# Counting copied bank by bank, and a mean pass that works two groups ahead with six buffers

**Profiler page.** The page is one execution under the profiler, slowest core; times in us unless marked ns, Lnnn a source line. Parts: engine busy times, 40 slices in busy tenths (PEclk is TensorE's granted clock), DMA queues, the critical chain, the costliest instruction groups (busy, mean ns, idle before and its releaser), DMA issues. The chain is left out here.

```text
span 5760.1 us, 86696 instructions
## 1 busy us (share of the span) xinstructions
PE 4063.1 (71%) x18851; PEld 2698.4 (47%) x18851; DVE 3650.7 (63%) x12419; ACT 2576.4 (45%) x6179; POOL 3477.1 (60%) x3574
## 2 busy tenths in 40 slices
PE   5668886666775778777757777677787765666665
PEld 2356664553443656665623333356666652222222
DVE  6768873336887555555558888555555546766666
ACT  1235543335887222222247777412222215677777
POOL 0047770006776777777756666677777755666665
PEclk9999995558998898999989999889888887888887
DMA  3244444555665333333333333233333333333333
GB/s 86 95 119 149 153 136 112 125 122 122 151 149 125 99 103 102 104 103 103 100 84 104 104 103 104 82 101 103 102 101 101 103 85 95 96 109 104 109 107 94
DMA packets 635824, 626.52 MB, mean 109 GB/s; under 512 B 116723, under 2 KB 472540, under 8 KB 635744
## 3 DMA queue, kind: packets, MB, share of 16 engines
q1 hardware_dynamic: 492426, 341.32, 20.8%
q0 software_dynamic: 101120, 207.49, 15.1%
q10 hardware_dynamic: 42198, 76.82, 3.5%
HBM read 363.35 MB, written 261.97 MB: 109 GB/s over the span
## 5 line engine op out<-in xcount | busy, mean ns | idle before, releaser
L1553 POOL DMA_INDIRECT n_ag<-proj_rows,n_node_at x784 | 750.5, 957 | 575.0 <-issue 287.3
L624 POOL DMA_INDIRECT edge_rows<-s_rows,s_place x392 | 381.6, 973 | 476.2 <-issue 468.6
L1606 PE MATMUL banks<-n_h1T,w 128*128 128x512 f32 (+1 forms) x784 | 523.6, 804 | 165.7 <-ACT n_h1T L1647 165.7
L1295 POOL DMA_INDIRECT a_hd<-h,a_ix x392 | 395.2, 1008 | 129.8 <-issue 124.3
L1078 POOL DMA_INDIRECT z_mg<-mean_rows,z_node_at x392 | 385.6, 984 | 132.6 <-issue 124.0
L1295 POOL DMA_INDIRECT a_hd<-x,a_ix x392 | 387.0, 987 | 130.0 <-issue 124.8
L1295 POOL DMA_INDIRECT a_hs<-x,a_ix x392 | 375.6, 958 | 141.0 <-issue 107.3
L635 DVE TENSOR_TENSOR same<-slant,ages 128x512 f32<-128x512 f32 x294 | 203.6, 692 | 398.4 <-ACT ages L806 258.7
L1295 POOL DMA_INDIRECT a_hs<-h,a_ix x392 | 376.3, 960 | 125.7 <-issue 107.0
L1432 PE MATMUL banks<-ident,a_hs 128*128 128x128 f32 x784 | 153.6, 328 | 407.3 <-DMA a_hd<-h,a_ix 203.2
L1597 PE MATMUL banks<-ident,n_xh 128*128 128x128 f32 (+1 forms) x784 | 139.5, 305 | 423.6 <-ACT n_xh L1023 423.6
(11 more groups left out here) (212 smaller groups left out, 10885.7 us busy)
## 6 DMA issues: line engine op xcount, KB each, us to landing
attn_rows<-a_ar SPq DMA_DIRECT2D x196, 272.0 KB
proj_rows<-a_po SPq DMA_DIRECT2D x196, 256.0 KB
m_rows<-edge_rows SPq DMA_DIRECT2D x98, 262.0 KB
snap<-snapb SPq DMA_DIRECT2D x99, 256.0 KB
mean_rows<-m_mo SPq DMA_DIRECT2D x98, 258.0 KB, 3.4
s_past<-snap SPq DMA_DIRECT2D x98, 256.0 KB
s_rows<-in_edge_attr SPq DMA_DIRECT2D x97, 256.0 KB
z_xr<-in_x SPq DMA_DIRECT2D x97, 256.0 KB, 3.2
```

The lines of the kernel that those rows point to most:

```text
L624: pool.indirect_dma_start(edge_rows, bass.IndirectOffsetOnAxis(place[g.u][:, c:c + 1], 0), rows[g.u][:, c, :], None).then_inc(s_scat[g.u], 16)
L1295: pool.indirect_dma_start(to[g.u][:, c, :], None, table, bass.IndirectOffsetOnAxis(ix[g.u][:, c, k:k + 1], 0))\
L1553: pool.indirect_dma_start(ag[g.u][0:g.P, c, :], None, proj_rows, bass.IndirectOffsetOnAxis(at[g.u][0:g.P, c:c + 1], 0))\
L1606: pe.matmul(banks[:, bank, 0:W], w1[:, l, 128 * k:128 * (k + 1)], h1T[g.u][:, 0:W], start=True, stop=True).then_inc(s_w1, 1)
```

**Starting point.**

| what | before |
|---|---|
| median of 3 runs | 5764.07 us (5736.95 to 6424.91) |
| the profiled execution's own time | 5761.8 us |
| its span in the profile | 5760.1 us |
| TensorE busy | 4063.1 us (71%) |
| VectorE busy | 3650.7 us (63%) |
| ScalarE busy | 2576.4 us (45%) |
| GpSimd busy | 3477.1 us (60%) |
| granted TensorE clock, mean | 0.864 |
| `turn` in the mean pass, one transpose | 0.38 us |
| DMA rate in the fastest of the page's 40 slices | 153 GB/s |

**Computes.**

```python
def _layernorm(x): ...                       # over the 128 features
def L0(x, edge_feats, glob, W, src, dst):    # first layer, dst is sorted here
    sums = segment_sum(edge_feats, dst, 50000)
    counts = segment_sum(ones(50000), dst, 50000)
    mean_edge = sums / maximum(counts, 1.0)[:, None]
    out = concatenate([x, mean_edge, glob[0] for every node], axis=1)
    return softplus(out @ W.T) - log(2.0)
def L1(h, src, dst, ...):                    # two graph transformer layers
    for l in range(2):
        Q, K, V = h @ Wq + bq, h @ Wk + bk, h @ Wv + bv        # 8 heads of 16
        score = exp(clip(einsum(K[src], Q[dst]) / sqrt(16), -5, 5))
        attn = segment_sum(V[src] * score, dst) / (segment_sum(score, dst) + 1e-6)
        h = layer_norm(h + attn @ Wo + bo) * g1 + be1
        h = layer_norm(h + relu(h @ W1 + b1) @ W2 + b2) * g2 + be2
    return h
x = _layernorm(x + L0(x, edge_attr, ...))
x = _layernorm(x + L1(x, src, dst, ...))
```

**Patch.** Counting: each PSUM bank has its own signal from TensorE, its own copy and its own signal from ScalarE, so both semaphores count two per group. TensorE waits for the copy of the one bank that it is about to write.

Mean pass: row and result buffers go from 4 to 6, stores are issued 5 steps behind the loads instead of 3, `turn`, `lines` and `age` run two groups ahead of the sums, and `back`, `keep` and `matrix` one group ahead. The work itself is the same. The loop bounds in `over_groups` are written for any U; for U of 2 and 4 they give the numbers of before.

```diff
--- before.py
+++ after.py
@@ -60,7 +60,7 @@
 
 def over_groups(eng, step, lag=0, U=2):
 
-    first, last = (10, (GROUPS - 4) // 2 * 2) if U == 2 else (12, (GROUPS - 4) // 4 * 4)
+    first, last = -(-10 // U) * U, (GROUPS - 4) // U * U
     for n in range(first):
         step(group(n, U))
     with eng.Fori(first // U, last // U) as h:
@@ -337,7 +337,7 @@
                 sp.dma_start(snaps[0, :, :], snapb[0][:, :, :].rearrange("p k f -> p (k f)")).then_inc(s_st[0], 16)
 
                 def step(g):
-                    sp.wait_ge(s_snap, g.n + 1)
+                    sp.wait_ge(s_snap, 2 * (g.n + 1))
                     sp.dma_start(snaps[g.n + 1, :, :], snapb[1 - g.u][:, :, :].rearrange("p k f -> p (k f)"))\
                       .then_inc(s_st[1 - g.u], 16)
                 over_groups(sp, step)
@@ -353,7 +353,7 @@
 
                 def step(g):
                     if from_group(g, 2):
-                        dve.wait_ge(s_mm, g.n - 1)
+                        dve.wait_ge(s_mm, 2 * (g.n - 1))
                     at = bass.ds(g.n * T, T)
                     dve.tensor_tensor(oh_hi[g.u][:, :, 0:HI], iotab[:, 0:HI].unsqueeze(1).to_broadcast([128, T, HI]),
                                       digits[:, at, 0:1].to_broadcast([128, T, HI]), ALU.is_equal).then_inc(s_hi, 1)
@@ -369,26 +369,27 @@
                     first = isinstance(g.n, int) and g.n == 0
                     pe.wait_ge(s_hi, g.n + 1)
                     pe.wait_ge(s_lo, g.n + 1)
-                    if from_group(g, 1):
-                        pe.wait_ge(s_snap, g.n)
                     for k in range(2):
+                        if from_group(g, 1):
+                            pe.wait_ge(s_snap, 2 * g.n - 1 + k)
                         for c in range(T):
                             last = pe.matmul(banks[:, k, 0:RADIX], oh_hi[g.u][:, c, 128 * k:128 * (k + 1)],
                                              oh_lo[g.u][:, c, :], start=first and c == 0, stop=c == T - 1,
                                              skip_group_check=True)
-                    last.then_inc(s_mm, 1)
+                        last.then_inc(s_mm, 1)
                 over_groups(pe, step)
 
             @block.scalar
             def _(act):
                 def step(g):
-                    act.wait_ge(s_mm, g.n + 1)
                     if from_group(g, 1):
                         if g.u == 1:
                             act.wait_ge(s_st[0], (g.h + 1) * 16)
                         else:
                             act.wait_ge(s_st[1], g.h * 16)
-                    act.activation(snapb[1 - g.u][:, :, :], banks[:, 0:2, 0:RADIX], ACT.Copy).then_inc(s_snap, 1)
+                    for k in range(2):
+                        act.wait_ge(s_mm, 2 * g.n + 1 + k)
+                        act.activation(snapb[1 - g.u][:, k, :], banks[:, k, 0:RADIX], ACT.Copy).then_inc(s_snap, 1)
                 over_groups(act, step)
 
 
@@ -650,7 +651,7 @@
         with ExitStack() as c2:
             sem, pair = semaphores(c2, "m_")
             own = scratch(c2, "m_")
-            U = 4
+            U = 6
             feat = [own(f"rows{u}", [128, T, WS]) for u in range(U)]
             mo = [own(f"mo{u}", [128, T, WM]) for u in range(U)]
             headc = own("headc", [GROUPS, T, 1])
@@ -673,7 +674,7 @@
 
             @block.sync
             def _(sp):
-                LAG = 3
+                LAG = 5
                 split = edge_rows.rearrange("(g c p) f -> g c p f", p=128, c=T)
                 tail_line = edge_rows.rearrange("(a t p) f -> a t p f", a=1, p=128)
 
@@ -730,11 +731,14 @@
                     sum_same(pe, g, feat[g.u], WM, sums_at(g), s_mm)
 
                 turn(group(0, U))
+                turn(group(1, U))
+                back(group(0, U))
 
                 def step(g):
-                    back(g)
+                    if near(g, 2):
+                        turn(near(g, 2))
                     if near(g, 1):
-                        turn(near(g, 1))
+                        back(near(g, 1))
                     sums(g)
                 over_groups(pe, step, U=U)
                 pe.wait_ge(s_ends, 32)
@@ -779,12 +783,14 @@
 
                 dve.wait_ge(s_first, 2)
                 age(group(0, U))
+                age(group(1, U))
+                matrix(group(0, U))
 
                 def step(g):
-                    if near(g, 0):
-                        matrix(g)
                     if near(g, 1):
-                        age(near(g, 1))
+                        matrix(near(g, 1))
+                    if near(g, 2):
+                        age(near(g, 2))
                     if near(g, -1):
                         share(near(g, -1))
                 over_groups(dve, step, 1, U=U)
@@ -818,12 +824,14 @@
                     last.then_inc(s_mean, 1)
 
                 lines(group(0, U))
+                lines(group(1, U))
+                keep(group(0, U))
 
                 def step(g):
+                    if near(g, 2):
+                        lines(near(g, 2))
                     if near(g, 1):
-                        lines(near(g, 1))
-                    if near(g, 0):
-                        keep(g)
+                        keep(near(g, 1))
                     if near(g, -1):
                         mean(near(g, -1))
                 over_groups(act, step, 1, U=U)
```

**Forecast.** The prediction took counting and the mean pass as each bound by a ring of waits between engines, not by one full engine: 5764 - 52 (counting) - 115 (mean pass) = about 5600 us, 2.8% faster, range 5530 to 5680.

**After the run.** Faster: a run takes 3.3% less time than it did.

The changed kernel takes 5559.0 us (median of 4 runs, 5555.88 to 5561.98) against 5757.67 for the kernel before in the same comparison: a ratio of 0.9666, 95% interval 0.9637 to 0.9696, so 3.3% faster. The profiled execution spans 5554.2 us, against 5760.1. One run of the kernel before took 6424.91 us, over 10% above the others, and the ratio leaves it out as a slow one.

The account below looks back on a forecast made before the run.

Parts of the forecast that it names:

- two rings of waits between engines: Counting and mean pass: each stage is bound by a ring of waits between engines, not by one full engine.
- Counting, forecast 52 us: Counting stage: copies bank by bank save 0.53 us per group over 98 groups, 52 us.
- the pace of VectorE: Counting: what is left is VectorE's two one-hot builds, 1.219 + 0.975 = 2.19 us, say 2.25 with handover, per group.
- The 2.78 us of before: Counting in the kernel before: 65 groups in 180 us, 2.78 us each.
- Mean pass, forecast 115 us: Mean pass: a group falls from 4.27 to 3.1 us, 98 times 1.17, 115 us.
- the matmuls' ring: Mean pass before, 4.27 us a group: one-hot, eight matmuls, turning back, turning in, ScalarE's line and ages, which VectorE's next one-hot awaits.
- the next ring: Mean pass after: turning back through ages, one-hot, reciprocal, copies to matmuls two groups on and turns; 3.35 us a group, gain 90.
- a lifted clock: Mean pass: if TensorE at 91% busy lifts the clock, its times halve; about 2.6 us a group, gain 164 us.
- The 3.1: Mean pass: 3.1 us a group, taken between 3.35 at the lower clock and 2.6 at the lifted clock.
- TensorE's share in it, 3.05 us: Mean pass: TensorE alone needs 3.05 us a group at its lower clock (granted 0.50).
- DMA as a possible brake: Mean pass: full DMA engines would need about 2.2 us for a group's 520 KB; at 2.6 they may already hold back.
- Its way to slower: Mean pass: more outstanding transfers cut DMA from 124 to 105 GB/s, 4.95 us a group, adding 67 us: 5779 us; slower 0.02.

**Why the prediction was right.**

**The main cause.** The kernel became 3.3% faster, 5757.67 to 5559.0 us, because two rings of waits between engines were opened. Counting gave 69 us in the traces, and with that edit alone the kernel took 5666.96 us, 70 us less than the kernel before beside it (ratio 0.9876). The mean pass gave 106 us in the traces (418.5 to 312.0), and only by its two parts together. With the six buffers and the stores 5 steps behind, but the old order, the kernel took 5650.52 us: the mean pass was 9 us shorter than with counting alone, and the difference in the whole time is not clear of noise. With the new order, but four buffers and stores 3 behind, it took 6075.88 us, 409 us more than with counting alone.

**The time.** The prediction said 5600 us, range 5530 to 5680, and 2.8% faster. Sign, size and range held. Part of that is luck: counting was put too low by 17 us and the mean pass too high by 9.

**Counting, forecast 52 us: right mechanism, one term mis-sized.** It said that each copy would hide under the other bank's matmuls and VectorE's two builds would be left. TensorE's wait for the copies fell from 60.4 us to 5.3 over 60 to 240 us, and VectorE's idle time from 43.8 to 2.4. TensorE's matmuls also became quicker, which the prediction did not foresee. Where they ran at the old speed in the changed kernel, two groups in a row took 4.42 us, 2.21 each against 2.78, so the hidden copies account for most of the gain without it. The term that was off is the pace of VectorE, taken as the sum of the two mean durations plus a handover, 2.25 us. It measured 2.09, and 2.02 start to start, since the durations listed for consecutive operations overlap. The 2.78 us of before held.

**Mean pass, forecast 115 us: about the right size, for a partly wrong reason.** It said that working ahead takes the one-hot and the ages out of the matmuls' ring; the matmuls' wait did go from 1.25 us a group, behind the one-hot, to 0.4. It took 3.1 us a group and 3.18 was measured. But the step that led there failed. It put the eight sum matmuls and the turns (TensorE's turning in and turning back) into the next ring (3.35 us a group), and said that a lifted clock would shorten it to 2.6. The clock was not lifted: granted 0.50 through the stage, with TensorE 88% busy. And quicker sums would not have mattered: with half of the sum matmuls left out, a group still took 3.18 us and the kernel 0.9674 of the time before, against 0.9666. The ring that sets the pace runs between ScalarE and VectorE by the order of their lists: ages, one-hot, alike, scan, count, reciprocal, five copies, line, ages, 3.21 us in the timeline. With the count and reciprocal moved to the front of VectorE's list, beside the halved matmuls, a group fell from 3.18 to 2.57 us and the kernel to 0.9566 of the time before. The 3.1 was a choice between two figures of a ring that wasn't the limit, and that it came within 3% is luck. TensorE's share in it, 3.05 us, was a sum of durations that overlap; TensorE was busy 2.8 us of a group.

**DMA as a possible brake: not met here.** The prediction feared that the engines might hold back at 2.6 us a group. They carried 168 GB/s at a share of 0.69 in the changed kernel, and 207 GB/s at 0.84 with the shorter ring of 2.57 us. There TensorE waited for a load in 31 of some 54 groups, 19.1 us in 140, so the fear has some ground at that pace; what sets the 2.57 us was not tried. Its way to slower, a rate that falls under more outstanding transfers, did not show.

**What it left out.** It gave no price for the number of buffers, nor for how far the stores stand behind the loads. The new order pays only with one number, stores 5 steps behind the loads instead of 3: with six buffers and the new order but stores 3 behind, the kernel took 6100.49 us, 1.0585 of the time before. TensorE then waited about 6.0 us per group for a load (468.1 us, 78 times), because the load needed next stood in SyncE's queue behind the store of a mean just being made, and TensorE's list put the turning in of that load first. The six buffers did not soften that. Whether four buffers with stores 5 behind would do was not tried.

**What stays open.** 24.5 us of the difference between the two profiles lie in stages whose code is the same. Eight profiled executions of this code scattered over 31 us there, without following the mean pass. And in counting, the edit also came with quicker matmuls (below). That the hidden copies shorten a group without them is read from a few groups of one trace and from the stage with that edit alone, which took 216.0 us with more of its matmuls at the old speed, against 212.1; whether quicker matmuls without hidden copies would have done as much was not tried.

**What to carry to other kernels.**

When one engine's list is moved ahead by a group, write down for each engine what now stands ahead of what, the DMA queue's list included: a load that is needed a step earlier must not stand behind a store that is made a step later. Two parts of a change that each lose or give little alone can be worth much together, so a part is not judged by its own run. Listed durations of neighbouring operations can overlap, so their sum is an upper bound of an engine's work, and its busy time over the groups is the better figure. When the engine with the largest busy share is close to the stage's period, follow one whole period in the timeline before calling it the limit: here the ring ran past it.

**What was not expected of the hardware.**

The matmuls of counting ran at two speeds, and at first the granted-clock column did not tell which. Before, eight took 1.87 us, and the column read 1.00 throughout the stage. In the changed kernel sixteen took 3.57 us, and six microseconds later eight took 1.03; the column read 1.00 for both. TensorE's timeline of the changed kernel shows the rise:

```profile
40.73 3.57 PE L376 MATMUL banks<-h_oh_lo,h_oh_hi 128*128 128x256 bf16 x16 [11.32 <-ACT snapb L392]
...
46.87 1.03 PE L376 MATMUL banks<-h_oh_lo,h_oh_hi 128*128 128x256 bf16 x8 [0.89 <-DVE h_oh_lo L360]
```

The window of the same kernel for these matmuls alone (length, busy us of the matmuls and of the weight loads, granted clock, DMA share, GB/s):

```profile
40.00:44.00 4.00, 3.27 (x16) 2.13 (x16) 1.00 0.23 88
```

Sixteen matmuls after an idle time of 11.32 us took 0.22 us each while the column read 1.00. So in the early part of this trace a 1.00 is not evidence of the upper level of 2.4 GHz; the duration of a known shape is. Nor is it in the profile before, where the column read 1.00 all through counting. From its first fall on, some 55 us into the changed kernel, the column does follow. These two rows of TensorE's timeline there are a slow and a quick group:

```profile
178.32 1.89 PE L376 MATMUL banks<-h_oh_lo,h_oh_hi 128*128 128x256 bf16 x8 [0.84 <-DVE h_oh_lo L360]
...
191.19 1.04 PE L376 MATMUL banks<-h_oh_lo,h_oh_hi 128*128 128x256 bf16 x8 [0.84 <-DVE h_oh_lo L360]
```

The window of the first (178.30 to 180.20 us) reads 0.50, that around the second (189.20 to 195.00) reads 1.00, and the 0.90 of the stage as a whole is a mixture of the two. The Trainium skill, page "TensorE: Matmul & The Clock Gate", section "Wait — 56ns, not 53.3ns?", gives start to start as columns over 1.2 GHz at the lower level and columns over 2.4 GHz plus some 2.5 ns at the upper. For 256 columns that makes an estimate of 213 and 109 ns; the traces show 1.87/8 = 234 and 1.04/8 = 130 ns, both about 20 ns more, and so agree on which level is which. The section "Seeing it yourself" of the same page warns that the clock's trace events were observed to be unreliable on trn2; the reading of 1.00 beside 0.22 us agrees.

In the new order the pace of counting hardly depends on the level. In a stretch where the matmuls fell back to the slow speed for several groups (180 to 200 us), 77 matmuls ran in 20 us, against 80 and 79 in the stretches on either side. Windows as above:

```profile
160.00:180.00 20.00, 11.59 (x80) 7.51 (x80) 0.93 0.34 131
180.00:200.00 20.00, 13.51 (x77) 8.16 (x77) 0.79 0.31 118
```

Within it, two groups in a row at the slow speed took 4.42 us from the first start to the start behind them:

```profile
184.89 3.73 PE L376 MATMUL banks<-h_oh_lo,h_oh_hi 128*128 128x256 bf16 x16 [1.11 <-DVE h_oh_lo L360]
189.31 1.05 PE L376 MATMUL banks<-h_oh_lo,h_oh_hi 128*128 128x256 bf16 x8 [0.69 <-ACT snapb L392]
```

That is 2.21 us a group, against 2.78 for the old order at the same matmul speed. The trace of counting alone says the same of the whole stage: the column reads 0.84 there over 80 to 160 us, against 0.92 in the changed kernel, and the stage took 216.0 us against 212.1.

Why the matmuls sped up in all kernels with the new counting (median duration 273 ns against 418) was not settled. By the rows, the old order with quick matmuls would take about 1.04 + 0.86 = 1.90 us a group, less than VectorE's pace of 2.02. So quicker matmuls alone might have brought counting to the same place; that is an estimate, and it was not tried.

Second, in the mean pass the clock stayed at 0.50 for the 220 us of the window with TensorE 88% busy, while in the scatter stage just before it had been 1.00 (800 to 840 us of the kernel before) at about the same share (window with all five engines):

```profile
800.00:820.00 20.00, 17.68 (x111) 14.38 (x112) 17.60 (x72) 10.25 (x24) 15.08 (x16) 1.00 0.49 159
```

In this trace the share of busy time alone does not tell which level a stage gets.
